# Attention whose scores are made a second time with keys on partitions

### What is the reference?

```
x: (64, 128, 256)   ctx: (64, 128, 256)   float32
q = (layernorm(x) @ wq.T + bq) / 4 ; k = ctx @ wk.T + bk ; v = ctx @ wv.T + bv   # 16 heads of 16
s[h, r, c] = q[h, r] . k[h, c]  where c <= r, else float32 min     # 128 x 128 per head
x = x + tanh(g_xattn) * (softmax(s) @ v @ wo.T + bo)
t = layernorm(x) ; probs = softmax(t @ gate_w.T) ; top 2 of 8 experts
x = x + tanh(g_ffn) * (sum over the top 2 of prob_e * silu(t @ expert_w[e].T + expert_b[e])) @ combine_w.T
```

### What does the change do?

The scores are made twice. Queries and keys are split into three bf16 parts each by GpSimd, stored to two DRAM buffers, and loaded back as stacks QS and KS with the features of one head in six combinations on 96 partitions, all 16 heads side by side. The first scores have queries on partitions and contract 96 rows; the mask is added by a matmul of a bf16 identity with a bf16 mask, and VectorE reduces four heads in one instruction. The 32 negated maxima of a sequence are split in two bf16 parts, transposed by a matmul, copied out and moved by DMA into two further rows of QS, opposite to rows of ones in KS. The second scores have keys on partitions and contract 98 rows. ScalarE takes the exponential of four heads in one instruction into eT (in the space of the raw expert weights), and GpSimd sets the part above the diagonal to zero. Values (with zeros between heads) and ones are stationary, 32 columns wide, in fp32, and four of them write four groups of 32 PSUM partitions; the sums come beside the outputs. The output is born transposed, so its four transposes go. The pair has five steps as before, most work in the first four; the experts' weights are prepared ahead of the loop, not within the first pair's attention. Before each use of a PSUM bank TensorE waits for the last reader of it by name ("turn").

Added lines of the core (the functions that they replace stand in the kernel above; the order of the steps is cut):

```diff
+        q_part = sb("q_part", [P, 3, KC, 2 * P], BF16)
+        k_part = sb("k_part", [P, 3, KC, 2 * P], BF16)
+        QS = sb("QS", [P, H, 2, P], BF16)
+        KS = sb("KS", [P, H, 2, P], BF16)
+        ident_b = sb("ident_b", [P, P], BF16)
+        causal_b = sb("causal_b", [P, P], BF16)
+        vz = sb("vz", [P, 2, KC, 4, 4 * HD])
+        one_z = sb("one_z", [P, 4 * HD])
+        neg_max = sb("neg_max", [P, 2, KC, 4, 2])
+        max_part = sb("max_part", [P, 2, 2, H], BF16)
+        max_row = sb("max_row", [2 * H, 2, P], BF16)
+        eT = w_nat[:, 6:6 + NE].rearrange("p u k (g t) -> p u (k g) t", t=P)
...
+        S_BANK = [0, 2, 0, 1, 0, 2, 1, 0]
+        T_BANK = [0, 1, 2, 0, 2, 1, 0, 2]
+        E_BANK = [5, 6, 6, 5, 6, 5, 6, 5]
+        O_BANK = [7, 7]
+        ROW_BANK = [4, 3]
+        PREP_BANK = [0, 1, 2, 5, 6, 7]
+        MASK_PE = range(8)
...
+            def keep_parts(part, dram, split, kept, stacked, p):
+                wait_alone(sp, stacked, 48 * p)
+                for t, value in enumerate((1, 3, 4)):
+                    wait_alone(sp, split, 4 * p + value)
+                    for a in range(KC):
+                        sp.dma_start(dram[t, :, a, :, :].rearrange("d h t -> h d t"), part[:, t, a, :]).then_inc(kept, 16)
...
+            def stack_queries(p):
+                wait_alone(sp, q_kept, 96 * p + 96)
+                wait_alone(sp, st_done, 8 * p)
+                src = rows_of(q_kept_dram)
+                dst = QS[:].rearrange("p h s t -> p (h s t)")
+                width = H * 2 * P
+                sp.dma_start(dst[0:3 * HD], src[0].unsqueeze(0).broadcast_to([3, HD, width])).then_inc(q_stacked, 16)
+                sp.dma_start(dst[3 * HD:5 * HD], src[1].unsqueeze(0).broadcast_to([2, HD, width])).then_inc(q_stacked, 16)
+                sp.dma_start(dst[5 * HD:6 * HD], src[2]).then_inc(q_stacked, 16)
...
+            def stack_maxima(p, s):
+                wait_alone(sp, row_ready, 2 * p + s + 1)
+                wait_alone(sp, st_done, 8 * p - 4 * (1 - s))
+                for t in range(2):
+                    sp.dma_start(QS[PARTS + t:PARTS + t + 1, :, s, :], max_row[t * H:(t + 1) * H, s, :]
+                                 ).then_inc(row_stacked, 16)
...
+                if on[0]:
+                    load_context(p[0])
+                    load_x(p[0])
+                if on[1]:
+                    stack_keys(p[1])
+                    keep_queries(p[1])
+                    stack_queries(p[1])
+                    stack_maxima(p[1], 0)
+                if on[0]:
+                    keep_keys(p[0])
+                    load_residual(p[0])
...
+            def scores(p, u):
+                s, a, m = u // 4, u // 2 % 2, u % 2
+                bank = banks[S_BANK[u]]
                 if u == 0:
+                    pe.wait_ge(q_stacked, 48 * p + 48)
+                    pe.wait_ge(k_stacked, 48 * p + 48)
+                if u in MASK_PE:
+                    mm(bank[:, :], ident_b[:], causal_b[:].unsqueeze(1).broadcast_to([P, 4, P]), start=True, stop=False)
+                for g in range(4):
+                    h = 8 * a + 2 * g + m
+                    last = mm(bank[:, g * P:(g + 1) * P], QS[0:PARTS, h, s, :], KS[0:PARTS, h, s, :],
+                              start=u not in MASK_PE, stop=u not in MASK_PE or g == 3)
+                last.then_inc(s_done, 1)
+            def transpose_maxima(p, s):
+                pe.wait_ge(part_step, 4 * p + 2 * s + 2)
+                mm(banks[ROW_BANK[s]][0:2 * H, 0:P], max_part[:, s, :, :], ident_b[:], start=True, stop=True
+                   ).then_inc(row_done, 1)
+            def scores_T(p, u):
+                s, a, m = u // 4, u // 2 % 2, u % 2
+                bank = banks[T_BANK[u]]
+                pe.wait_ge(row_stacked, 64 * p + 32 * s + 32)
+                for g in range(4):
+                    h = 8 * a + 2 * g + m
+                    last = mm(bank[:, g * P:(g + 1) * P], KS[0:PARTS + 2, h, s, :], QS[0:PARTS + 2, h, s, :],
+                              start=True, stop=True)
+                last.then_inc(st_done, 1)
+            def times_v(p, r):
+                s, a = divmod(r, 2)
+                bank = banks[O_BANK[s]]
+                if r == 0:
+                    pe.wait_ge(v_ready, 2 * p + 2)
+                pe.wait_ge(masked, 8 * p + 2 * r + 2)
+                o, z = a * P, (2 + a) * P
+                for m in range(2):
+                    for c0, w in ((o, vz[:, s, a]), (z, None)):
+                        for g in range(4):
+                            l = one_z[:, m * 32:(m + 1) * 32] if w is None else w[:, g, m * 32:(m + 1) * 32]
+                            last = mm(bank[32 * g:32 * g + 32, c0:c0 + P], l, eT[:, 2 * r + m, g, :],
+                                      start=m == 0 and w is not None, stop=m == 1, skip_group_check=True)
                 last.then_inc(pv_done, 1)
...
             def exps(p, u):
+                act.wait_ge(st_done, 8 * p + u + 1)
+                wait(act, pv_done, 4 * p + u // 2 - 3)
+                nc.scalar.activation(eT[:, u, :, :], banks[T_BANK[u]][:, :].rearrange("p (g t) -> p g t", g=4),
+                                     ACT.Exp).then_inc(exp_ready, 1)
+            def rows_out(p, s):
+                act.wait_ge(row_done, 2 * p + s + 1)
+                wait(act, row_stacked, 64 * p - 32 * (1 - s))
+                nc.scalar.activation(max_row[:, s, :], banks[ROW_BANK[s]][0:2 * H, 0:P], ACT.Copy).then_inc(row_ready, 1)
...
             def row_max(p, u):
+                s, a, m = u // 4, u // 2 % 2, u % 2
+                bank = banks[S_BANK[u]]
+                wait_alone(dve, s_done, 8 * p + u + 1)
+                if u in MASK_PE:
+                    last = v.tensor_reduce(neg_max[:, s, a, :, m], bank[:, :].rearrange("p (g t) -> p g t", g=4), AX_X,
+                                           ALU.max, negate=True)
+                else:
+                    wait_alone(dve, max_ready, 8 * p + u - 1)
+                    for g in range(4):
+                        last = v.tensor_tensor_reduce(unused[:, u % 2, g, :], bank[:, g * P:(g + 1) * P], causal,
+                                                      -1.0, 3.4e38, ALU.add, ALU.min,
+                                                      accum_out=neg_max[:, s, a, g, m:m + 1])
                 last.then_inc(max_ready, 1)
+            def split_maxima(p, s):
+                nm = neg_max[:, s].rearrange("p a g m -> p (a g m)")
+                dve.wait_ge(max_ready, 8 * p + 4 * s + 4)
+                wait(dve, row_done, 2 * p - (1 - s))
+                v.tensor_copy(max_part[:, s, 0, :], nm).then_inc(part_step, 1)
+                dve.wait_ge(part_step, 4 * p + 2 * s + 1)
+                v.tensor_tensor(max_part[:, s, 1, :], nm, max_part[:, s, 0, :], ALU.subtract).then_inc(part_step, 1)
+            def values_out(p):
+                dve.wait_ge(v_done, p + 1)
+                wait(dve, pv_done, 4 * p)
+                bias = bv_row[:].rearrange("p (x r d) -> p x r d", r=2, d=HD)
+                for s in range(2):
+                    v.tensor_tensor(vz[:, s].rearrange("p a g (r d) -> p (a g) r d", d=HD)[:, :, 0:4:3, :],
+                                    banks[VALUES][:, s * C:(s + 1) * C].rearrange("p (x r d) -> p x r d", r=2, d=HD),
+                                    bias, ALU.add).then_inc(v_ready, 1)
+            def normalise(p, s):
+                bank = banks[O_BANK[s]][:, :].rearrange("p (n a t) -> p n a t", n=2, a=KC)
+                dve.wait_ge(pv_done, 4 * p + 2 * s + 2)
+                v.reciprocal(inv_sum[:], bank[:, 1]).then_inc(inv_ready, 1)
+                dve.wait_ge(inv_ready, 2 * p + s + 1)
+                wait(dve, oTl_ready, p)
+                v.tensor_tensor(oT[:, :, s, :], bank[:, 0], inv_sum[:], ALU.mult).then_inc(o_ready, 1)
...
+            def split_first(p, x, part, rest, ready, kept, done):
+                wait_alone(pool, kept, 96 * p)
+                wait_alone(pool, ready, p + 1)
+                round_to(part[:, 0], x[:]).then_inc(done, 1)
+                pool.wait_ge(done, 4 * p + 1)
+                g.tensor_tensor(rest[:], x[:], part[:, 0], ALU.subtract).then_inc(done, 1)
+            def split_rest(p, part, rest, done):
+                wait_alone(pool, done, 4 * p + 2)
+                round_to(part[:, 1], rest[:]).then_inc(done, 1)
+                pool.wait_ge(done, 4 * p + 3)
+                g.tensor_tensor(part[:, 2], rest[:], part[:, 1], ALU.subtract).then_inc(done, 1)
...
+            def mask(p, u):
+                wait_alone(pool, exp_ready, 8 * p + u + 1)
+                g.affine_select(eT[:, u, :, :], eT[:, u, :, :], pattern=[[0, 4], [1, P]], compare_op=ALU.is_ge,
+                                fill=0.0, base=0, channel_multiplier=-1).then_inc(masked, 1)
...
```

More of the change, by code:

```diff
@@ L164, in flamingo_block @@
         y = sb("y", [P, 2, C])
-        table = sb("table", [P, 2])
+        table = sb("table", [P, 12])
```

(143 more changed lines are left out.)

652 lines of the change are left out of this document (293 added, 359 removed).

### Where does the old version spend its time?

How to read it: one execution, slowest core, us unless ns; L and a number is a source line. 1 busy time by engine, 2 the same in 40 slices (tenths; PEclk the granted TensorE clock), 3 DMA queues, 4 the chain that set the end, 5 groups by cost and what they waited for, 6 DMA issues and landing times.

```text
span 1262.6 us, 31410 instructions
## 1 busy us (share of the span) xinstructions
PE 1128.1 (89%) x9014; PEld 981.8 (78%) x9014; DVE 1042.4 (83%) x4009; ACT 909.2 (72%) x2192; POOL 588.6 (47%) x965
## 2 busy tenths in 40 slices
PE   4788899898989999898998989999898999989886
PEld 4677777787877888777787877778787788877774
DVE  4779888878888888988878888887888888898873
ACT  3777767877677777767778676787767777776763
POOL 3554435545444554434555443554544554443410
PEclk8889989989898998989989898998989999898997
DMA  5101101110101110101110010110010111010000
GB/s 155 29 24 35 35 17 33 33 33 17 33 17 33 33 33 17 33 17 33 33 33 25 25 33 17 33 33 29 20 33 17 33 33 33 17 33 10 18 9 17
DMA packets 41836, 37.76 MB, mean 30 GB/s; under 512 B 5320, under 2 KB 41808, under 8 KB 41808
## 3 DMA queue, kind: packets, MB, share of 16 engines
q1 hardware_dynamic: 41808, 37.42, 9.7%
HBM read 29.02 MB, written 8.39 MB: 30 GB/s over the span
## 4 chain that ended last, share of the span: by engine, by line
PE 77%; DVE 10%; issue 9%; ACT 1%; SPq 1%; DVEq 1%; DMA 0%; POOL 0%; ACTq 0%; POOLq 0%
PE bank L428 22%; PE bank L371 13%; PE bank L385 11%; PE bank L362 9%; PE bank L394 9%; PE bank L353 5%; DVE mix L911 2%; PE bank L413 2%; PE bank L492 2%; DVE neg_s L866 2%; PE bank L414 2%; DVE oT_lo L802 2%; DVE o_sum L890 1%; DVE w_nat L827 1%; ACT e_q L626 1%
## 5 line engine op out<-in xcount | busy, mean ns | idle before, releaser
L626 ACT ACTIVATE e_q<-neg_s,neg_max 128x128 f32<-128x128 f32 x1024 | 323.0, 397 | 41.2 <-DVE neg_max L866 41.2
L911 DVE SCALAR_TENSOR_TENSOR mix<-act_e,w_tok,mix 128x256 f32<-128x256 f32 x448 | 265.9, 650 | 4.5 <-ACT act_e L643 4.5
L866 DVE CUSTOM_DVE_ANT_0 neg_s<-bank,cst 128x128 f32<-128x128 f32 x1024 | 230.0, 284 | 13.5 <-PE bank L385 12.1
L873 DVE TENSOR_TENSOR e_lo<-bank,e_hi 128x512 f16<-128x512 f32 x256 | 175.8, 687 | 59.4 <-ACT e_hi L633 58.0
L428 PE MATMUL bank<-ew_hi,x2T_hi 128*128 128x512 f32 x512 | 215.9, 422 | 1.3 <-ACT act_e L643 1.3
L428 PE MATMUL bank<-ew_hi,x2T_lo 128*128 128x512 f32 x512 | 203.2, 397 | 0.0
L428 PE MATMUL bank<-ew_lo,x2T_hi 128*128 128x512 f32 x512 | 202.4, 395 | 0.0
L643 ACT ACTIVATE act_e<-bank 128x512 f32<-128x512 f32 x256 | 152.5, 597 | 60.2 <-PE bank L428 60.2
L1067 POOL TENSOR_SCALAR k_round<-k 128x512 fp32r<-128x512 f32 x32 | 19.9, 621 | 374.8 <-ACT k L689 374.8
L633 ACT ACTIVATE e_hi<-bank 128x512 f16<-128x512 f32 x256 | 152.4, 595 | 37.0 <-PE bank L394 34.2
L394 PE MATMUL bank<-cst,e_q 128*128 128x128 f32 x1024 | 167.6, 290 | 4.3 <-DVE e_lo L873 4.0
(11 more groups left out here) (133 smaller groups left out, 2843.8 us busy)
## 6 DMA issues: line engine op xcount, KB each, us to landing
x_in<-in_x_dram SPq DMA_DIRECT2D x32, 256.0 KB, 2.7
c_in<-in_ctx_dram SPq DMA_DIRECT2D x32, 256.0 KB, 2.8
x_res<-in_x_dram SPq DMA_DIRECT2D x32, 256.0 KB, 2.9
out_dram<-y SPq DMA_DIRECT2D x32, 256.0 KB, 2.2
w_nat<-in_L_ffn_expert_w_dram SPq DMA_DIRECT2D x8, 256.0 KB, 4.5
w_nat<-in_L_xattn_wq_dram SPq DMA_DIRECT2D x1, 256.0 KB, 5.2
w_nat<-in_L_xattn_wk_dram SPq DMA_DIRECT2D x1, 256.0 KB, 5.4
w_nat<-in_L_xattn_wv_dram SPq DMA_DIRECT2D x1, 256.0 KB, 5.6
```

Of the source, the lines that this page charges most:

```text
L626: last = nc.scalar.activation(e_q[:, u % 4, j, :], neg_s[:, u % 4, j, :], ACT.Exp, bias=neg_max[:, u, j:j + 1], scale=-1.0)
L866: last = v.tensor_tensor_reduce(neg_s[:, u % 4, j, :], S[u % 2][:, j * P:(j + 1) * P], causal, -1.0, 3.4e38, ALU.add, ALU.min, accum_out=n ...
L873: v.tensor_tensor(e_lo[:, u % 2, :, :], TB[:, :].rearrange("p (j t) -> p j t", j=4), e_hi[:, u % 2, :, :], ALU.subtract).then_inc(el_ready, 1)
L911: ins = v.scalar_tensor_tensor(out=mix[:, s, :], in0=term, scalar=w, in1=mix[:, s, :], op0=ALU.mult, op1=ALU.add)
```

### How fast was the old version?

| what | value |
|---|---|
| time, median of 3 | 1267.42 us |
| the profiled execution's own time | 1264.63 us |
| its span | 1262.6 us |
| granted TensorE clock, mean | 0.904 of full |
| TensorE busy | 1128.1 us (89%) |
| VectorE busy | 1042.4 us (83%) |
| ScalarE busy | 909.2 us (72%) |
| GpSimd busy | 588.6 us (47%) |
| first DMA queue | 37.42 MB, 9.7% of 16 engines' span |
| chain that ended last | TensorE 77%, VectorE 10%, issue 9% |
| one load of 256 KB, issue to landing | 2.7 us |
| expert matmuls (L428), 512 columns, starts at 648.39, 648.63, 648.86 us | 0.23 to 0.24 us apart |

### Did it help?

Change in run time: +38.8%.

The changed kernel took 1758.41 us (median of four runs, 1754.03 to 1762.21) against 1267.55 us before (median of four): a ratio of 1.388, 95% interval 1.383 to 1.393. The profiled execution took 1759.01 us.

What follows compares the result with a forecast made beforehand. Nothing alone bounded the roughly 36 us step, TensorE and VectorE waiting in order; TensorE's 31 us of issue plus 2.5 waiting would make 33.5, saving 80 us plus about 15 from fill and drain: 1,170 us, range 1,080 to 1,320.

Steps and rivals of the forecast that it cites:

- a 0.79 MB stack takes 2.6 us plus 2 of latency: Stack transfers through DRAM between pairs: priced at 305 GB/s, about 9 us from last transposed score to next first score.
- 8.5 us of matmuls: TensorE between one pair's last transposed score and the next's first: other matmuls, some 8.5 us, hide the transfers.
- The rival named as strongest: Fp32 column groups do not overlap: 64 matmuls cost 14 us, step 43 us, kernel about 1,480 us; slower overall 0.24.
- 31 us of TensorE work: TensorE's own issue per step after the change, which becomes the step once waits for two other engines go.
- 33.5 with waits: Forecast step in us for one pair of sequences, with 2.5 us of waiting added to TensorE's issue.
- The terms of the change: TensorE's added matmuls per pair (masks, scores, fp32 products), sum 9.5 us, making TensorE about 1 us heavier.
- removed were 9.6 against 8.5: TensorE work dropped per pair: transposes of exponentials, value matmuls and score pairs 8.1 us, plus 0.4 for output transposes.
- 80 us, and 15 more from fill and drain: Whole-kernel saving: 32 x 2.5 = 80 us from shorter steps, about 15 more from shorter fill and drain.
- forecast waits of 2.5 us a step: Waiting added to each TensorE step for the path through DRAM, including the row of maxima at 2 to 3 us.
- The 19 us: VectorE's loss per pair from maxima with copies, low exponentials and old normalisation; it gains about 8.5 us.
- alone left full: TensorE would be the only full engine after the change, with waits for the two others gone.
- forecast 9.5: ScalarE per pair: loses four small exponentials per unit and the high parts, 15 us, and gains 5.5.

### Why was the prediction wrong?

**The main cause: the round trip of the queries through DRAM.** The forecast was 1,170 us (1,080 to 1,320), the measured time 1758.4. TensorE waits for the stack of the queries in each of 32 steps, 531 us in all, where the kernel became 491 us slower. With queries and keys stacked only for the first pair, the changed kernel took 1201.0 us instead of 1758.4. With the keys stacked for every pair and only the queries' stack left out, it took 1204.2 us. So 554 us are the queries' path, and without it the change is faster than the kernel before.

**The step that failed: "a 0.79 MB stack takes 2.6 us plus 2 of latency", about 9 us for both stacks, hidden by 8.5 us of matmuls.** The 8.5 us were right: TensorE had work for 8.4 us after the last second scores, from 707.5 to 715.9 us. The way from there to the next pair's first scores was not 9 us but 25.3. The 9 us were two loads, their bytes divided by the queue's mean rate of 305 GB/s; the stores of the query parts had no term, and three things were not in the sum:

- *Form of the loads.* The query loads had landed 15.3 us after the last of them was issued, the key loads with as many bytes in about 5. Splitting the two broadcast loads into five of 16 rows, same bytes and same source rows, took the kernel to 1485.5 us: 273 of the 554 us. In the wait the DMA share was 0.20 down to 0.07, as much as three engines to one of 16; after the split it was 0.97 while they moved. The Trainium skill, "DMA: Bandwidth & Descriptors", section "Rules for kernel authors", states that a leading zero-stride broadcast of c copies confines a DMA to at most c engines. The runs agree on the count: 0.12 of 16, two engines, for the load of two copies left alone, and 0.19, three engines, for that of three. The rate was not even: three engines moved 57 GB/s and two 49, since a row took 0.31 us in one of three streams and 0.61 to 0.65 us in the two others. Why is open.
- *Issuing and order in one queue.* The six stores of the query parts take 4.1 us to issue and land 3.2 us after the start of the last issue, and they stood behind the three key loads, which wait for the last second scores. Moved ahead of those, on top of the split, they gave another 84 us (1401.6 us).
- *The round trip that is left.* Store, landing, load, landing, with single buffers: 1401.6 against 1204.2 us, 197 us. TensorE's idle time is 141 us of it, with a wait of 5.5 us in the profiled step, and 58 us are busy time at the slower clock behind the waits. Whether a second buffer would hide it was not tried.

**What I did not have in the sum: the clock.** The wait of 16.8 us drops the granted clock to 0.50, and TensorE's next 5.3 us run at it. Expert matmuls of 512 columns start 0.43 us apart there and 0.23 later, so by an estimate from these two distances this wait costs about 2.4 us more. The whole run gives less: TensorE is busy for 1126.4 us, against 1068.3 us for as many instructions when the queries' stack is left out, 58 us or 1.8 us a step. Its idle time (span less busy time) is 630.7 against 133.8 us, 497 us more; the two add up to the 555 us between the spans. With the shorter waits this cost did not shrink: after 7.6 us (both broadcast loads split) there were still 5.7 us at a mean of 0.55, after 5.5 us (the stores moved ahead as well) the 5.5 us behind had 0.69, and TensorE's busy time was 1131.2 and 1126.4 us in those two kernels.

**The rival named as strongest did not come about.** I put the danger in fp32 column groups that might not overlap (14 us a step, about 1,480 us in all). Eight recorded matmuls, four of the program's products, since the trace records each twice, take 0.22 us; a single score matmul of 128 columns takes 0.06:

```profile
703.04 0.42 PE L499 MATMUL bank<-w_nat,vz 128*32 128x128 f32 x8 [0.47 <-POOL w_nat L1279]
703.26 0.43 PE L499 MATMUL bank<-w_nat,one_z 128*32 128x128 f32 x8
703.47 0.43 PE L499 MATMUL bank<-w_nat,vz 128*32 128x128 f32 x8
703.69 0.43 PE L499 MATMUL bank<-w_nat,one_z 128*32 128x128 f32 x8
704.85 0.62 PE L483 MATMUL bank<-QS,KS 98*128 98x128 bf16 x8 [0.73 <-DMA QS<-max_row]
```

The distance from start to start over a step gives 4.05 us for all 64, forecast 3.8. The Trainium skill, "TensorE: Matmul & The Clock Gate", Part 3 on packing small matmuls, says that matmuls whose outputs lie on different groups of 32 partitions can run concurrently in the array; its figure for this is for three of them with 512 columns. The trace agrees: the 4.05 us are what an overlap of four at my assumed 0.22 us each gives.

**The forecast gain was too large as well, and the gain that there was came another way.** I took 31 us of TensorE work for the step and 33.5 with waits. Without any path through DRAM a step takes 35.2 us (from 604.02 to 639.26 us), of which 32.9 us are distances between starts and 2.4 idle; a step of the kernel before took 36.3 (from 640.69 to 676.94), of which 33.0 and 3.2. The terms of the change were close: masks 1.80 us (forecast 1.84), scores 1.91 and second scores 2.12 (3.84 for both), products 4.05 (3.8), together with the maxima 10.2 against 9.5; removed were 9.6 against 8.5.

The gain was to come from waits for VectorE and ScalarE that go: 80 us, and 15 more from fill and drain. With stacks for the first pair only the kernel gains 67 us, and over the whole run TensorE's idle time falls only from 134.5 to 126.0 us. What falls is its busy time, from 1128.1 to 1073.0 us, though by the starts above its work has grown by 0.6 us a step: the mean granted clock is 0.98 instead of 0.90. In the kernel before, nearly every step has one long wait for VectorE's low part of the attention output, and a stretch at 0.50 follows it (the wait's row, then two windows around 628.7 us, the granted clock in the third column from the end):

```profile
PE bank L371 <- DVE oT_lo L802: 79.7, 31, 2.6
625.30:628.70 3.40, 1.05 (x9) 1.08 (x10) 3.40 (x16) 2.11 (x4) 1.19 (x2) 1.00 0.00 0
628.70:639.00 10.30, 10.30 (x59) 9.30 (x57) 8.11 (x42) 5.58 (x17) 0.00 (x0) 0.50 0.00 0
```

With stacks for the first pair only, the same wait is 20.9 us in all, 0.6 us in the step above, and the clock stays at 1.00 for 1,116 us:

```profile
75.10:1191.20 1116.10, 1032.75 (x10498) 825.54 (x10490) 944.91 (x1828) 582.64 (x1160) 571.31 (x867) 1.00 0.09 29
```

That the shorter wait is what keeps the clock up is read from these rows; no run changes that wait alone. Even the forecast waits of 2.5 us a step would have brought about 1,280 us (1201 + 80, an estimate), level with before.

**The other engines.** VectorE was to lose 19 us a step and gain 8.5. In the changed kernel its busy time fell from 1042.4 to 974.9 us, 2.1 us a step instead of 10.5. Its added groups take 367 us, 11.5 a step; the reciprocals alone, 1.75 us for 256 elements, are 112 us of it. The weighted sum of the experts' outputs grew from 265.9 to 293.7 us. The 19 us were a sum of groups that overlap in time: before, the busy times of all groups add up to 1,204 us and the engine was busy for 1,042; in the changed kernel they are 1,009 and 975. So TensorE is not "alone left full": with stacks for the first pair only, VectorE is busy for 982 of 1199 us and has 38% of the chain that ended last, TensorE 36%. ScalarE fell by 9.4 us a step (forecast 9.5), and GpSimd stayed at 592 us (before 589). None of them ended a long wait: the longest was 2.4 us.

### What carries over to other kernels?

Price a transfer on the critical path by the whole chain, issue, landing of the store, issue, landing of the load, and by how many DMA engines the form of the access pattern can use, not by bytes over a mean rate; a sister transfer with the same bytes in the same trace shows what the form costs. When a wait is long, add the slow clock behind it, and look for such stretches in the kernel before as well: here waits of 2.6 us had them behind, and most of what the rest of the change won is that clock. Before counting a relief of another engine as a gain, look at how much TensorE's own starts already fill of a step, and take an engine's relief from its busy time and not from a sum of groups that overlap.

### What did the runs show of the hardware that was not expected?

- A load of 48 rows of 8 KB with three copies in a leading broadcast dimension moved 57 GB/s with three engines busy (a row took 0.31 us in one of its streams and 0.61 to 0.65 us in the two others), and one of 32 rows with two copies 49 GB/s with two; with 16-row loads the same queue moved 119 to 135 GB/s.
- Waits of 2.6 us, one in nearly every step of the kernel before, were followed by stretches at a granted clock of 0.50; the mean was 0.90, and 0.98 where that wait was 20.9 us in all instead of 79.7.
- Issuing one DMA took SyncE 0.34 to 0.41 us for the key loads and about 0.6 us for a store of 128 rows of 512 bytes in three dimensions.
- VectorE's reciprocal of 128 x 256 elements took 1,749 ns, where a subtraction of 128 x 512 from the same memory took 678:

```profile
L1057 DVE RECIPROCAL inv_sum<-bank 128x256 f32<-128x256 f32 x64 | 111.9, 1749 | 14.3 <-PE bank L499 13.8 <-issue 0.3
L952 DVE TENSOR_TENSOR xT_lo<-bank,xT_hi 128x512 fp32r<-128x512 f32 x32 | 21.7, 678 | 4.6 <-ACT xT_hi L767 4.6
```
